# Softplus tail as the larger of a log and a silu, with a new set-up and a new order of work

## The chip, the cores and the metric

One NeuronCore of a Trainium2 chip runs the whole kernel. The metric is device time of one execution in microseconds. Three runs of the kernel before gave 1391.89, 1392.12 and 1397.72; their median is 1392.12 us.

## The reference

The input `x` is 16 sequences of 512 rows of 128 numbers, all float32. A Mamba block and then a gated feed-forward block are applied, each between two layer norms and with a residual:

```
x = x + layernorm(mamba(layernorm(x)))
x = x + layernorm(ffn(layernorm(x)))

mamba(x):  xn = layernorm(x) * norm_w + norm_b;   x_ssm, z = split(xn @ W_in)
           x_conv = silu(causal depthwise conv of 4 taps over x_ssm + conv_b)
           dt_low, B, C = split(x_conv @ W_x)            # 64, 16 and 16 columns
           delta = softplus(dt_low @ W_dt + b_dt);   A = -exp(A_log)
           h_t = exp(delta_t * A) * h_{t-1} + delta_t * B_t * x_conv_t
           y_t = sum over 16 states of h_t * C_t, + D * x_conv_t
           return x + (y * silu(z)) @ W_out
ffn(x):    h = silu(x @ w1 * s1) * (x @ w2 * s2);  h = gelu(h @ h1 * hs1)
           h = gelu(h @ h2 * hs2);                 return h @ w3 * s3
```

The inner width of the Mamba block is 256 and that of the feed-forward block 512. The inputs are spread so that `delta` runs over many orders of magnitude. softplus(v) is computed as relu(v) + log(1 + u) with u = exp(-|v|); the second term is called the tail here. For a very small u, 1 + u is rounded to 1 in float32 and the log gives 0, so the tail needs another form there.

## The kernel before, in words

Channels or hidden units lie on the 128 partitions and time lies along the free axis, so a [128, 512] tile is one sequence of one chunk of channels. The 256 inner channels are two chunks; with 16 states a batch has 32 scan chunks, numbered q = 2n + c for state n and channel chunk c.

The recurrence is spread over four engines. ScalarE (ACT) writes the decay exp(delta * A) of chunk q into one of three PSUM banks, `ring[q % 3]` (`decays`, L332). GpSimd (POOL) multiplies `du` = delta * x_conv by the broadcast row B of state n, both channel chunks in one instruction, into one of eight `state` slots (`inputs`, L607). VectorE (DVE) runs the scan over time in place in the ring bank (`scans`, L767) and multiplies the result by the row of C back into the slot (`products`, L780). TensorE (PE) adds the 16 states of a batch into PSUM (`units`, L989). A decay must wait until DVE has taken the product of three chunks earlier out of the bank, and an input until PE has added the slot's state of eight earlier. The rows of B and C are written to DRAM (`store_rows`) and read back, broadcast to all partitions, in eight groups of two states with two buffers each (`b_groups`, `c_groups`); all DMAs are issued by SP's queue.

Each engine has its own list, `step(s)`, written out by hand, which is run for every batch: at step i the scans of batch i are mixed with the projections of batch i + 1, the feed-forward of batch i - 1 and the end of batch i - 2. `all_steps` writes the first and last steps out one by one (from i = -2 to i = 18) and loops over the rest, two steps to an iteration. An engine takes its instructions strictly in this order and stops at each wait on a semaphore. Work beside the scans uses three more PSUM banks, `work[0..2]`; which use goes to which bank is fixed by constants, and the extra arguments of PE's functions name the release to wait for.

The tail of softplus before (shapes 128x1024, both chunks at once): ACT takes u = exp(-|v|) (`softplus_exp`), its scaled square (`softplus_square`, L463) and log(1 + u) into `du` (`softplus_log`, L473). DVE then makes a short series of u from the square (`series`, L833), a mask of u < 2^-8 (`small`, L842), copies the series over the log where the mask is set (`take_series`, L848), adds the relu (`deltas`, L857) and multiplies by x_conv (`delta_u`, L865). The decays and inputs of the next batch wait for the last two.

ScalarE finds Exp, Ln, Silu and Gelu in different tables, which are loaded by ACT_TABLE_LOAD; loads are placed ahead of the activation that needs one, and `exp_table` loads by hand the one table that has both Exp and Ln. Before the change it is called once.

At the start, SP loads `x_in` of batch 0 and 23 constants. All engines wait for all of them (`consts_loaded`). The weights w1, w2 and h2 are split into a rounded upper part (ACT, L591) and the rest (POOL, L740); DVE finds the largest rest (`weights_lower`), and PE chooses one of two programs by it, one that leaves out the products with the rest if all are zero. Only then do the steps begin on PE.

## Time and profile before

| | before |
|---|---|
| median of 3 runs, us | 1392.12 |
| the profiled execution, us | 1392.0 |
| its span from the first to the last instruction, us | 1389.9 |
| busy share: PE, DVE, ACT, POOL | 78%, 85%, 80%, 67% |
| mean granted clock of PE, share of full | 0.924 |
| DMA moved, MB | 152.95 |

The profiled execution took 1392.0 us, of which 1389.9 lie between its first and its last instruction; the remaining 2.1 us are not seen by the rows. A group of the profile is all instructions of one line, engine, operation and shape: its count, its busy time in total, the mean length of one, then the time that the engine sat idle just before them and what ended that. Instructions of an engine overlap by some tenths of a microsecond, so start-to-start distances are a little shorter than lengths.

### The profile page before, as it was taken

The numbers are of one execution on the slowest core, as the hardware profiler recorded it, in microseconds if no ns is written. First come the engines' busy times: TensorE is split into PE (matmuls) and PEld (weight loads), VectorE is DVE, ScalarE is ACT, GpSimd is POOL, SyncE is SP. The second block draws the span as 40 slices with busy tenths as digits, with TensorE's granted clock in tenths as the row PEclk, the third lists the DMA queues.
The fourth block names the chain that finished last, engine by engine and source line by source line (L and its number), as shares of the span: only waits on it lengthen the run. The fifth ranks groups of instructions, "written<-read, shape, count | busy, mean of one in ns | idle before, by whom it ended". The sixth has DMA issues, their size and how long they took to land. (4 is left out here: it accounts for less than half of the span.)

```text
span 1389.9 us, 18855 instructions
## 1 busy us (share of the span) xinstructions
PE 1087.3 (78%) x4673; PEld 696.8 (50%) x4673; DVE 1177.9 (85%) x1754; ACT 1107.7 (80%) x1481; POOL 932.7 (67%) x855
## 2 busy tenths in 40 slices
PE   0646887888888888988788898888879888886856
PEld 0334555554646555454645555454545546464533
DVE  1299898998999999899999998998998999899820
ACT  1555898988798898889889897988888898987732
POOL 3376767868686767858676784867677586857422
PEclk9875999999999999999999999999999999998978
DMA  3243332424243342433333242334324242433200
GB/s 124 70 152 124 121 109 91 162 77 146 91 137 110 126 133 66 156 103 110 132 121 115 89 148 91 121 116 136 101 103 140 84 140 97 129 120 125 68 0 17
DMA packets 66323, 152.95 MB, mean 110 GB/s; under 512 B 6896, under 2 KB 32176, under 8 KB 65968
## 3 DMA queue, kind: packets, MB, share of 16 engines
q1 hardware_dynamic: 66224, 151.93, 33.3%
q14 instruction: 73, 0.60, 0.2%
q8 instruction: 26, 0.43, 0.1%
HBM read 146.67 MB, written 5.24 MB: 109 GB/s over the span
## 5 line engine op out<-in xcount | busy, mean ns | idle before, releaser
L607 POOL TENSOR_TENSOR state<-du,b_wide 128x1024 f32<-128x1024 f32 x256 | 598.6, 2369 | 203.6 <-DVE du L865 176.8
L767 DVE TENSOR_TENSOR_SCAN ring<-ring,state 128x512 f32<-128x512 f32 x512 | 615.4, 1220 | 66.9 <-ACT ring L332 61.4
L332 ACT ACTIVATE ring<-delta,a_neg 128x512 f32<-128x512 f32 x512 | 340.4, 683 | 61.4 <-DVE state L780 58.3
L780 DVE TENSOR_TENSOR state<-ring,c_wide 128x512 f32<-128x512 f32 x512 | 343.2, 682 | 5.1
L989 PE MATMUL y<-ident,state 128*128 128x128 f32 x2048 | 269.9, 287 | 33.3 <-DVE state L780 33.3
L989 PEld LDWEIGHTS y<-ident,state 128*128 128x128 f32 x2048 | 248.2, 149 | 77.3 <-DVE state L780 53.7
L1004 PE MATMUL work<-hid_a,h 128*128 128x512 f32 x512 | 247.2, 640 | 15.9 <-DVE hid_a L876 15.9
L332 ACT ACT_TABLE_LOAD x136 | 174.5, 1283 | 9.4 <-DVE state L780 7.0
L1004 PEld LDWEIGHTS work<-hid_a,h 128*128 128x128 f32 x512 | 103.7, 205 | 151.3 <-issue 128.6
L715 POOL TENSOR_TENSOR hid_b_lo<-whole,hid_b_hi 128x512 fp32r<-128x512 f32 x64 | 81.2, 1269 | 76.6 <-ACT whole L510 45.4
L1027 PE MATMUL work<-hid_b_hi,h_hi 128*128 128x512 f32 x256 | 78.0, 427 | 57.3 <-ACT hid_a L532 29.8
L1079 PE MATMUL work<-xn_t,w_conv 128*128 128x512 f32 x256 | 119.1, 608 | 3.6 <-ACT z_gate L407 3.6
L1027 PE MATMUL work<-xf_hi,w_hi 128*128 128x512 f32 x128 | 64.0, 500 | 50.8 <-ACT whole L495 38.0
L1027 PEld LDWEIGHTS work<-hid_b_hi,h_hi 128*128 128x128 f32 x256 | 45.0, 195 | 79.3 <-issue 72.8
L1079 PEld LDWEIGHTS work<-xn_t,w_conv 128*128 128x128 f32 x256 | 50.3, 197 | 54.2 <-issue 52.3
L1027 PE MATMUL work<-hid_b_lo,h_hi 128*128 128x512 f32 x256 | 77.2, 427 | 0.0
L532 ACT ACTIVATE hid_a<-work,hs 128x512 f32<-128x512 f32 x64 | 40.8, 687 | 34.2 <-PE work L1027 34.0
L510 ACT ACTIVATE whole<-work,hs 128x512 f32<-128x512 f32 x64 | 43.9, 686 | 29.8 <-PE work L1004 29.4
L1027 PEld LDWEIGHTS work<-xf_hi,w_hi 128*128 128x128 f32 x128 | 27.0, 211 | 81.0 <-issue 46.5
L510 ACT ACT_TABLE_LOAD x46 | 59.0, 1283 | 1.7 <-DVE hid_a L876 0.9
L1027 PEld LDWEIGHTS work<-hid_b_lo,h_hi 128*128 128x128 f32 x256 | 52.5, 205 | 13.1
L1004 PE MATMUL work<-hid_a,w 128*128 128x512 f32 x128 | 58.0, 596 | 0.8 <-ACT hid_a L532 0.8
(105 smaller groups left out, 1471.2 us busy)
## 6 DMA issues: line engine op xcount, KB each, us to landing
b_wide<-bc_rows SPq DMA_DIRECT2D x128, 512.0 KB, 4.3
c_wide<-bc_rows SPq DMA_DIRECT2D x128, 512.0 KB, 4.0
x_in<-in_x SPq DMA_DIRECT2D x16, 256.0 KB, 4.6
x_res<-in_x SPq DMA_DIRECT2D x16, 256.0 KB, 4.5
out<-out_t SPq DMA_DIRECT2D x16, 256.0 KB, 4.4
h<-in_h SPq DMA_DIRECT2D x1, 1024.0 KB, 5.2
state<-in_h SPq DMA_DIRECT2D x1, 1024.0 KB, 5.7
bc_rows<-dbl SPq DMA_DIRECT2D x16, 64.0 KB, 4.5
```

Source lines behind the costliest of these rows:

```text
L332: nc.scalar.activation(ring[q % RING][:, :], delta[:, s.slot(ahead), c, :], ACT.Exp, scale=a_neg[:, c, n:n + 1]).then_inc(decay_ready, 1)
L510: nc.scalar.activation(whole[:, o % 2, :], work[SECOND[o]][:, :], ACT.Gelu, scale=hs1[:, o:o + 1]).then_inc(g1_ready, 1)
L532: nc.scalar.activation(hid_a[:, o, :], work[THIRD[o]][:, :], ACT.Gelu, scale=hs2[:, o:o + 1]).then_inc(g2_ready, 1)
L607: nc.gpsimd.tensor_tensor(state[:, n % H_SLOTS, :, :], du[:, s.slot(ahead), :, :], b_wide[:, g % B_SLOTS, k:k + 1, :].to_broadcast([P, DC, ...
L715: nc.gpsimd.tensor_tensor(hid_b_lo[:, o, :], whole[:, o % 2, :], hid_b_hi[:, o, :].bitcast(F32), ALU.subtract).then_inc(lo_ready, 1)
L767: nc.vector.tensor_tensor_scan(ring[q % RING][:, :], ring[q % RING][:, :], state[:, n % H_SLOTS, c, :], 0.0, ALU.mult, ALU.add).then_inc(s ...
L780: nc.vector.tensor_tensor(state[:, n % H_SLOTS, c, :], ring[q % RING][:, :], c_wide[:, g % B_SLOTS, k, :], ALU.mult).then_inc(prod_ready, 1)
L989: done = mm(y_ps[c][:, t, :], rows[:, c, t * P:(t + 1) * P], ident[:, :], is_transpose=True, start=first and t == 0, stop=last, skip_group ...
L1004: done = mm(bank[:, :], w[:, k, o * P:(o + 1) * P], rows[:, k, :], start=k == 0, stop=k == HC - 1)
L1027: done = mm(bank[:, :], w[name][:, k, o * P:(o + 1) * P], rows[:, k, :], start=part == 0 and k == 0, stop=part == len(parts) - 1 and k == ...
L1079: done = mm(work[CONV[c]][:, :], w_conv[:, k, c * P:(c + 1) * P], xn_t[:, k:k + SEQ], start=k == 0, stop=k == TAPS - 1)
```

## The change

The tail becomes max(log(u + 1 - 2^-23), -2 * silu(-u)). The log's bias is a little below one, so that the log is not above the true value where u is tiny; -2 * silu(-u) = 2u / (1 + exp(u)) is close to u there, and is below the log for larger u. ACT computes a Silu where it computed the square, and DVE takes the larger of the two in one scalar_tensor_tensor, where it had three instructions.

```diff
-SERIES = 2.0 ** -8
-SQUARE_SCALE, SQUARE_BIAS, SERIES_REST = 3.0 ** -0.5, -0.75 * 3.0 ** -0.5, 13.0 / 16.0
+LOG_BIAS = 1.0 - 2.0 ** -23
...
-                    nc.scalar.activation(sp_abs[:, :, :], sp_u[:, :, :], ACT.Square, scale=SQUARE_SCALE,
-                                         bias=square_bias[:, 0:1]).then_inc(square_ready, 1)
+                    nc.scalar.activation(sp_abs[:, :, :], sp_u[:, :, :], ACT.Silu, scale=-1.0).then_inc(tail_ready, 1)
...
-                nc.scalar.activation(du[:, s.slot(ahead), :, :], sp_u[:, :, :], ACT.Ln, bias=1.0).then_inc(ln_ready, 1)
+                nc.scalar.activation(du[:, s.slot(ahead), :, :], sp_u[:, :, :], ACT.Ln, bias=log_bias[:, 0:1]).then_inc(ln_ready, 1)
...
-            def series(s, ahead):
...
-            def small(s, ahead):
...
             def take_series(s, ahead):
...
+                    dve.wait_ge(tail_ready, b + 1)
                     dve.wait_ge(ln_ready, b + 1)
...
-                    nc.vector.copy_predicated(du[:, s.slot(ahead), :, :], sp_u[:, :, :].bitcast(U32), sp_abs[:, :, :]).then_inc(series_done, 1)
+                    nc.vector.scalar_tensor_tensor(du[:, slot, :, :], sp_abs[:, :, :], -2.0, du[:, slot, :, :],
+                                                   ALU.mult, ALU.max).then_inc(series_done, 1)
```

The set-up is split. SP loads `x_in` and the 11 constants that the Mamba projections need (`early`); ACT's own queue issues the weights to be split and A_log (`weights`, 4 loads) and then the rest (`late`, 8). DVE takes the statistics of batch 0 before it waits for any constant. ACT's copies and POOL's subtractions of the split stand at the head of step -1, ahead of xh of batch 0; DVE's reduces and the sign of A stand at the head of step 0, behind `delta_u` of batch 0. PE runs steps -2 and -1 before it reads the largest rest, and chooses the program from step 0 on.

```diff
+            def weights_upper():
+                act.wait_ge(weights_loaded, WEIGHTS)
+                for n in stage:
+                    nc.scalar.activation(hi[n][:, :, :], stage[n], ACT.Copy).then_inc(w_hi, 1)
+                exp_table()
+                nc.scalar.activation(a_neg[:, :, :], a_neg[:, :, :], ACT.Exp).then_inc(a_exp, 1)
...
+            for to, source in weights:
+                act.dma_start(to, source).then_inc(weights_loaded, 16)
+            for to, source in late:
+                act.dma_start(to, source).then_inc(late_loaded, 16)
...
+                if s.fixed and s.i == 0:
                     weights_lower()
+                    lower_largest()
```

The order of every engine's step is new, and so are the banks of `work` and their releases. A step now begins where `delta_u` of its batch is done. On ACT, `exp_table` is called by hand ahead of the decays after each group of gelus or silus:

```diff
+                decays(s, 0, range(0, 3))
+                second_gelus(s, -2, range(0, 3))
+                exp_table()
+                decays(s, 0, [3])
+                gated_rows(s, -1, [0])
+                decays(s, 0, [4])
+                gated_rows(s, -1, [1])
+                decays(s, 0, [5])
                 normed_rows(s, 1)
+                decays(s, 0, [6, 7])
+                second_gelus(s, -2, [3])
+                z_silus(s, 1, [0])
+                exp_table()
+                decays(s, 0, [8, 9])
+                o1_normed(s, -1)
+                decays(s, 0, [10])
                 result(s, -2)
+                decays(s, 0, [11, 12])
                 z_silus(s, 1, [1])
                 x_conv_silus(s, 1, [0, 1])
+                exp_table()
+                decays(s, 0, [13])
+                copy_x_dbl(s, 1)
+                decays(s, 0, [14])
                 upper_rows(s, -1)
+                decays(s, 0, [15])
+                gates(s, -1, [0, 1])
+                exp_table()
+                decays(s, 0, [16])
+                softplus_abs(s, 1, [0])
+                decays(s, 0, [17])
+                softplus_relu(s, 1, [0])
+                decays(s, 0, [18])
                 finish(s, -2)
+                decays(s, 0, [19])
                 gates(s, -1, [2, 3])
+                exp_table()
+                decays(s, 0, [20])
+                softplus_abs(s, 1, [1])
+                decays(s, 0, [21])
+                softplus_exp(s, 1)
+                decays(s, 0, [22])
+                softplus_log(s, 1)
+                decays(s, 0, [23])
                 first_gelus(s, -1, [0])
                 first_gelus_upper(s, -1, [0])
+                exp_table()
+                decays(s, 0, range(24, 27))
+                softplus_tail(s, 1)
+                exp_table()
+                decays(s, 0, [27])
+                softplus_relu(s, 1, [1])
+                decays(s, 0, [28, 29])
...
+                exp_table()
+                decays(s, 0, [30])
+                skips(s, 1, [0, 1])
+                decays(s, 0, [31])
```

The "..." near its end stands for first_gelus and first_gelus_upper of chunks 1, 2 and 3. DVE's new step is, in words: products and scans 29 to 31 of the batch before, scans 0 and 1, then scans and products 0 to 28 one or two apart. Between them stand: gate 0 after product 0 and gate 1 after product 1; `add_residual` before product 5; `o1_stats` after scan 6; `x2_stats` after scan 10; `lower_rows` after product 12; `result_stats` after product 14; gated products 0 to 3 after scans 16, 17, 18 and 19; `pre_stats` (two batches ahead) after scan 21; `take_series` after scan 27, `deltas` after product 27 and `delta_u` after product 28.

POOL's new step: inputs 0 and 1, xh of the next batch, inputs 2 and 3, the last addition of batch i - 3, inputs 4 and 5, the root of o1, input 6, `add_x`, input 7, the root of x2 and its rows, the outer norm of the next batch, input 8, the root of fin, inputs 9 to 14, the first subtraction of hid_b_lo, `pre_root`, input 15, the other three subtractions. SP's: C 1, B 2 and 3, the store of the result, C 2, B 4, C 3, `load_residual`, B 5, `store_rows` of the next batch, C 4 and 5, B 6 and 7, `load_x` (two batches ahead), C 6, then B 0, C 7, B 1 and C 0, where B 0, B 1 and C 0 are of the next batch.

PE's new step, as far as `lower_rows` depends on it:

```diff
+                    units(s, -1, [14])
+                    third_layer(s, -2, 1, (g1hi_ready, -2, HC, 2))
+                    units(s, -1, [15])
+                    third_layer(s, -2, 2, (g1hi_ready, -2, HC, 4))
+                    gated_turn(s, -1, 0, (g2_ready, -2, HC, 1), (relu_ready, 0, DC, 1))
+                    turn_normed(s, 1, (g2_ready, -2, HC, 3), (relu_ready, 0, DC, 2))
+                    add_skip(s, 0)
+                    gated_turn(s, -1, 1, (g2_ready, -2, HC, 2), (dbl_ready, 0, 1, 1))
+                    units(s, 0, [0])
                     project_out(s, -1, (ygts_ready, -1, DC, 1))
+                    third_layer(s, -2, 3, (ygts_ready, -1, DC, 2), (g2_ready, -2, HC, 2))
+                    w_gate(s, 1, 0, (o1_ready, -1, 1, 1), (relu_ready, 0, DC, 1))
+                    last_layer(s, -2, (g2_ready, -2, HC, 4))
+                    w_in(s, 1, 0, (xn_ready, 1, 1, 1))
+                    w_gate(s, 1, 1, (zgate_ready, 1, 2, 1))
+                    w_in(s, 1, 1, (yf_ready, -2, 1, 1), (ygts_ready, -1, DC, 2), (dbl_ready, 0, 1, 1))
+                    turn_result(s, -2, (xconv_ready, 1, DC, 1), (g2_ready, -2, HC, 3))
+                    project_x(s, 1, (xconv_ready, 1, DC, 2))
+                    turn_rows(s, -1, (dbl_ready, 1, 1, 1), (yf_ready, -2, 1, 1))
```

Behind it follow the first and second layers of batch i - 1 mixed with units 1 to 13 and `w_delta` of the next batch, and third_layer 0.

## Rows read from the trace of the kernel before

**Rows 1.** The page: busy time and share of each engine, with instructions.
```profile
PE 1087.3 (78%) x4673; PEld 696.8 (50%) x4673; DVE 1177.9 (85%) x1754; ACT 1107.7 (80%) x1481; POOL 932.7 (67%) x855
```

**Rows 2.** One line, L865 (`delta_u`): shortest, median, longest; first and last start.
```profile
L865 DVE TENSOR_TENSOR du<-delta,x_conv x16: 1202/1208/1230, 63.9 to 1239.9; 128x1024 f32<-128x1024 f32 x16
```

**Rows 3.** Busy us of each engine (instructions) in two stretches between starts of L865.
```profile
126.44:1239.94 1113.50, 931.64 (x4063) 597.49 (x4064) 1025.55 (x1511) 971.44 (x1293) 802.34 (x725) 0.94 0.35 116
1239.94:1389.90 149.96, 99.78 (x415) 64.95 (x413) 81.27 (x143) 77.32 (x112) 68.05 (x63) 0.86 0.16 53
```

**Rows 4.** Waits of DVE from 126.4 to 1239.9: total us, times, longest.
```profile
DVE ring L767 <- ACT ring L332: 53.5, 66, 3.0
```

**Rows 5.** Groups of DVE from 126.4 to 1239.9: the softplus tail.
```profile
L833 DVE SCALAR_TENSOR_TENSOR sp_abs<-sp_abs,sp_u 128x1024 f32<-128x1024 f32 x14 | 39.2, 2798 | 0.0
L848 DVE COPY_PREDICATED du<-sp_u,sp_abs 128x1024 f32<-128x1024 uint32 x14 | 18.0, 1286 | 0.0
L842 DVE TENSOR_SCALAR sp_u<-sp_u 128x1024 uint32<-128x1024 f32 x14 | 9.5, 677 | 0.3 <-ACT du L473 0.3
```

**Rows 6.** L833 over the span; one L833 and POOL beside it; POOL's subtraction.
```profile
L833 DVE SCALAR_TENSOR_TENSOR sp_abs<-sp_abs,sp_u x16: 1211/2806/3252, 57.5 to 1230.3; 128x1024 f32<-128x1024 f32 x16
...
671.93 3.25 DVE L833 SCALAR_TENSOR_TENSOR sp_abs<-sp_abs,sp_u 128x1024 f32<-128x1024 f32 x1
...
667.03 7.08 POOL L607 TENSOR_TENSOR state<-du,b_wide 128x1024 f32<-128x1024 f32 x3
...
L715 POOL TENSOR_TENSOR hid_b_lo<-whole,hid_b_hi 128x512 fp32r<-128x512 f32 x64 | 81.2, 1269 | 76.6 <-ACT whole L510 45.4
```

**Rows 7.** Groups of ACT from 126.4 to 1239.9: first and last load group, Square.
```profile
L332 ACT ACT_TABLE_LOAD x125 | 160.4, 1283 | 9.0 <-DVE state L780 6.8
...
L532 ACT ACT_TABLE_LOAD x14 | 18.0, 1283 | 2.9 <-PE work L1027 2.7
...
L463 ACT ACTIVATE sp_abs<-sp_u,square_bias 128x1024 f32<-128x1024 f32 x14 | 16.1, 1151 | 0.5
```

**Rows 8.** DVE in order of time (start us, length us): scan, product, scan.
```profile
643.60 1.22 DVE L767 TENSOR_TENSOR_SCAN ring<-ring,state 128x512 f32<-128x512 f32 x1
644.85 0.69 DVE L780 TENSOR_TENSOR state<-ring,c_wide 128x512 f32<-128x512 f32 x1
645.46 1.22 DVE L767 TENSOR_TENSOR_SCAN ring<-ring,state 128x512 f32<-128x512 f32 x1
```

**Rows 9.** ACT in order of time: two silus, then the next decays.
```profile
713.65 1.27 ACT L495 ACTIVATE whole<-work,s 128x512 f32<-128x512 f32 x2
...
716.23 1.30 ACT L332 ACTIVATE ring<-delta,a_neg 128x512 f32<-128x512 f32 x2
```

**Rows 10.** DMA issues: KB each, median us from issue to landing.
```profile
b_wide<-bc_rows SPq DMA_DIRECT2D x128, 512.0 KB, 4.3
```

**Rows 11.** The start in order of time: DVE, then POOL.
```profile
18.05 1.23 DVE L973 TENSOR_TENSOR w_conv<-du 128x1024 f32<-128x1024 f32 x1 [17.12 <-DMA state<-in_h]
...
28.41 2.29 DVE L888 TENSOR_REDUCE lo_max<-h_lo 128x1 f32<-128x2048 f32 x1 [7.53 <-POOL w_lo L740]
...
31.91 0.16 DVE L891 TENSOR_REDUCE lo_row<-lo_max 128x1 f32<-128x3 f32 x1
...
67.69 1.23 DVE L767 TENSOR_TENSOR_SCAN ring<-ring,state 128x512 f32<-128x512 f32 x1 [2.54 <-POOL state L607]
...
21.44 4.50 POOL L740 TENSOR_TENSOR h_lo<-state,h_hi 128x2048 fp32r<-128x2048 f32 x1 [21.00 <-ACT h_hi L591]
...
32.59 1.75 POOL L658 TENSOR_SCALAR xh<-x_in,nmean,r 128x128 f32<-128x128 f32 x4 [0.22 <-POOL r L652]
```

**Rows 12.** PE in order of time: last_layer, project_out, w_in (of channel chunk 0).
```profile
683.92 3.60 PE L1004 MATMUL work<-hid_a,w 128*128 128x512 f32 x8
...
693.49 2.05 PE L1054 MATMUL work<-w_out,yg_t 128*128 128x128 f32 x16 [0.77 <-ACT yg_t L343]
...
696.24 3.60 PE L1079 MATMUL work<-xn_t,w_conv 128*128 128x512 f32 x8
```

More of the change, by code:

```diff
@@ L65, in stand, with all_steps @@
     engine.sem_inc(passed, 1)
-def all_steps(engine, step):
-    for i in range(-AHEAD, LOOP_FROM):
+def all_steps(engine, step, first=-AHEAD):
+    for i in range(first, LOOP_FROM):
         step(Step(i // 2, i % 2))
@@ L794, in pre_stats @@
             def pre_stats(s, ahead):
-                if s.has(ahead):
+                if s.has(ahead) and not (s.fixed and s.i == -AHEAD):
                     dve.wait_ge(x_loaded, (s.i + ahead + 1) * 16)
@@ L935, in step @@
+                scans(s, 0, [13])
+                products(s, 0, [12])
+                lower_rows(s, -1)
+                scans(s, 0, [14])
+                products(s, 0, [13])
+                scans(s, 0, [15])
+                products(s, 0, [14])
+                result_stats(s, -2)
+                products(s, 0, [15])
+                scans(s, 0, [16])
                 gated_products(s, -1, [0])
-                products(s, 0, [9])
-                scans(s, 0, [10])
+                products(s, 0, [16])
@@ L958, in step @@
+                scans(s, 0, [20])
+                products(s, 0, [20])
+                scans(s, 0, [21])
+                pre_stats(s, 2)
                 scans(s, 0, [22])
[L959 removed]
+                products(s, 0, [21])
                 scans(s, 0, [23])
[L961 removed]
+                products(s, 0, [22, 23])
                 scans(s, 0, [24, 25])
```

336 lines of the change are left out of this document (142 added, 194 removed).

## The prediction

> **What bounds the kernel now.** I read the busy times first. VectorE (DVE) leads with 85% of the span, ScalarE (ACT) follows with 80% [rows 1]; the mean hides a start and an end, so I cut the span where a batch becomes ready: L865 (`delta_u`) runs once per batch, 16 times, from 63.9 to 1239.9 [rows 2]. The stages: 63.93 us to the first L865, 62.51 us to the second, 1113.50 us for the next 14 batches, 149.96 us from the last L865 to the end [rows 2, 3]. The 14 batches are the kernel: 1113.50/14 = 79.54 us each. DVE is busy 1025.55/14 = 73.25 of these, idle 6.29; ACT 69.4 busy, POOL 57.3. So DVE sets the period, with ACT 4 us behind it. The waits of DVE there say who holds it up: 53.5 us, 3.8 a batch, go to a decay that ACT has not delivered [rows 4], the rest to many small ones. A new order can attack only these 6.3 us; a cheaper tail attacks the 73.25. The chain of waits reaches back only some 50 us and says nothing of the loop.
>
> **The softplus tail on DVE.** Out go the series (L833, mean 2.80 us in the loop), the comparison (L842, 0.68) and the predicated copy (L848, 1.29): 4.76 us a batch [rows 5]. In comes one scalar_tensor_tensor, 128x1024, both inputs in SBUF: the very form of L833. L833 took 1.21 to 3.25 us [rows 6]. The 3.25 us one began at 671.93 while POOL ran three input products from 667.03 to 674.11, and ended 1.07 after them, about the length of the shortest [rows 6]. So the work is 1.21 and the rest is waiting for POOL. Bounds for the new one: 1.21 and 3.25. In the new order POOL reaches its last input product (unit 15) just before it, so I take 1.7, nearer the low row. Net: 73.25 - 4.76 + 1.7 = 70.2 us busy a batch.
>
> The Trainium skill has a rule for this (SBUF — State Buffer, Who interferes with whom): a VectorE instruction with two SBUF inputs and a GpSimd instruction that reads SBUF exclude each other for the whole instruction, and whoever issues first wins. The rows above agree (a wait up to POOL's end, then the full 1.2). It speaks against the new order: today `deltas` and `delta_u` run while POOL waits for L865; afterwards POOL's unit 15 and its three hid_b_lo subtractions fall beside them. Taken at its worst it gives the time of rival C.
>
> **ACT.** Square (1.15 us) becomes a Silu over the same 1024 elements; the nearest row is Square's own, so I put it at no change (0.1 either way in a batch would be lost in ACT's 4 us of room) [rows 7]. Table loads: in the loop 18 a batch (six groups from 125 down to 14, 251 in 14 batches) of 1.28 us each [rows 7]. In the new step I count 8 for exp, 4 for gelu, 5 for silu = 17: Ln needs none of its own now, the Silu tail brings two. Net -1.4 us a batch of ACT, off the path by itself. A gain at no cost: the exp load is now issued ahead of the decay's wait instead of behind it; of the 9.0 us that ACT idled ahead of those loads, 6.8 were a wait for DVE (0.5 a batch).
>
> **The order.** What the new order is worth can't be read from a row, so I walk one step with the rows' cadences: a scan followed by its own product 1.25, product 0.61 (0.08 less than its 0.69, by overlap), other scan 1.12 (1.22 less as much) [rows 8]; decay 0.65; two Silus and the load behind them 2.58 [rows 9]. t=0 is product 29, after `delta_u`. ACT may run three chunks ahead (three ring banks), which is 3x1.86 = 5.6 us of DVE less the chunk in hand, so a block of loads and gelus over some 4 us reaches DVE. DVE then waits: 0.4 at scan 3 (gelu load, three gelus, exp load: 4.6); 0.5 at scan 8 (gelu, silu and exp load with two activations: 5.3); 0.8 at scan 13 (z and conv silus); 1.4 at `lower_rows`, which now stands behind conv silu, `project_x`, `copy_x_dbl`, `turn_rows`, `upper_rows`; 0.4 at scan 16; 0.7 at the third gated product; 0.8 at scan 24; 0.5 at scan 27 (Silu tail); 0.7 at scans 30 and 31 (load, six gelus, load: 6.7, but three DVE passes over 1024 elements lie beside it). Sum 6.2, back at product 29 at t=75.2, with the tail at 1.2; at 1.7 it is 75.7. One adds hand-over times that such a walk misses (0.3): **76.0 us**, or 3.54 less than now. So I expect DVE's idle time to stay near 6 us and the gain to be its removed work.
>
> Moved with it, at no cost in the walk: SP's queue. C group 1 goes out when the last product is done (t=4.4) and, with the median 4.3 us of landing [rows 10], is there by 9, five us before product 4. B group 6 goes out behind C 5 (product 15, t=41) and inputs 8 and 9 (t=45), and lands about when POOL wants it (49.7). `store_rows`, `load_x` and `load_residual` follow in the same queue and each has 15 us or more; if one blocks SP, B 6 is first to be late. POOL now waits for `result_stats` (t=40.7) before input 9 (done 45.0, scan 18 at 46.4): 1.4 us of cover, the thinnest. PE gets a serial stretch, taken up in rival B.
>
> **Start.** Now everything waits for the last of 23 loads at 18.05; POOL splits the weights from 21.44 until DVE can reduce them at 28.41, then comes `pre_root`, xh starts at 32.59, the first scan is at 67.69 [rows 11]. New: statistics and `pre_root` of batch 0 come first, weights come by ACT's own queue. POOL's 7.0 us of splitting still stands ahead of xh; with weights at 13 (between 9, two landings of [rows 10], and today's 18) and 1.9 of ACT copy (21.44 less 18.05, less 1.5 for a table load and a short exp), POOL ends at 21.9 and xh starts there, 10.7 earlier. Given back: about 1 for exp and silu loads on the way to `delta_u`, and the reduces of the split (28.41 to 32.07, 3.7) that now stand between `delta_u` and the first decay, some 2 beyond POOL's first input (2.4). Net -8, bounds 0 to -15.
>
> **End.** The last batch's own scans shorten by about 7 (no next batch, same lead). Behind them the FFN chain of batch 15 runs alone; the exp loads are now unconditional, so four extra loads (a pair around `finish`, a pair between the gelus) and `finish` itself fall on it: +5. Net -2, bounds -9 to +7.
>
> **Sum**, against the profiled execution (1392.0; the median of the runs is 1392.12, so the same): -8 (start) -3 (first full batch: 4.76 - 1.7) -14x3.54 = -49.6 -2 (end) = -62.6: **1329 us**. Its own range is 1305 to 1350 (period 74.6 to 77.5).
>
> **Rivals.**
> A. The order gains nothing and the tail keeps waiting for POOL: 73.25 - 4.76 + 2.8 = 71.3, idle 6.3, period 77.6. 14x1.94 = 27, and -8 -2 -2: 1353. For it: ACT is at 68 of 76 us and bound to DVE by three banks; idle time of the kind in rows 4 is hard to remove. Against: in the walk fewer scans are directly followed by their own product. Chance 0.25.
> B. Slower. PE becomes a serial chain ahead of `lower_rows`. Between gated rows and `turn_rows` PE now does, in order and each released by the step before: project_out 2.05, third_layer, w_gate, last_layer 3.60, w_in 3.60, w_gate, w_in 3.60, turn_result, project_x, turn_rows [rows 12]; with third_layer and project_x at half a last_layer, w_gate at 0.9 and a turn at 0.8 (from w_in and project_out by their columns) about 20 us, with some eight hand-overs to ACT, DVE or POOL between; DVE stands at `lower_rows` for what it is late. In the walk it is late by 1.4. Start, first batch and end bring 13, so it decides at a period of 80.5, 4.5 us later; if each hand-over costs 0.7 more (ACT in a table load when PE's result comes) it is 5.6 later: 81.6, +29 - 13 = 1408. Against: today DVE loses only 2.5 a batch (6.3 - 3.8) to all waits but those for decays, so such hand-overs are cheap. Chance 0.10.
> C. POOL and DVE exclude each other at `take_series`, `deltas` and `delta_u`: at most 2.04 (3.25 - 1.21) and twice a subtraction's 1.27 [rows 6], 4.6 a batch, of which 0.5 is in my sum: period 80.1, 1387; half of it 78.0, 1358. For it: rows 6. Against: DVE may be first, then POOL waits, which costs nothing. Chance 0.10, half of it within no change.
> That the change doesn't do what it says would show as an unchanged L833 group; no chance of its own.
>
> **Numbers.** Forecast 0.55, A 0.25, B 0.10, C 0.10. Range for 8 in 10: from a period of 74 (14x5.54 = 78, and 13: 1301) to C's upper part: 1300 to 1374. The measurement tells apart 0.5%, about 7 us. Faster: 0.55+0.25+0.05 = 0.85; same 0.05; slower 0.10.
>
> **What would show it.** One 128x1024 tail instruction near 1.2 to 1.7 us where three were; L865 starts 76 us apart; DVE busy near 70 and idle near 6 a batch; 17 loads a batch; first scan near 60; last L865 to the end near 148. Wrong if L865 starts lie 79 or more apart, if `xf_lo` waits several us for `xf_hi`, or if the new tail takes 2.8.

## The result, and the profile after

The changed kernel takes 1314.05 us (median of 4 runs, 1313.08 to 1316.18) against 1392.22 of the kernel before beside it (1391.89 to 1397.72): a ratio of 0.943 [0.940, 0.946]. The forecast was 1329 with a range of 1300 to 1374, so the time lies in the range, 15 us below the forecast. The gain, however, came in the main from another place than the forecast gave: from the order more than from the tail.

The page after (answers to [rows 1]), then the starts of `delta_u` (now L885, answers to [rows 2]), then the 14 batches and the end (answers to [rows 3]; the third number from the right is TensorE's mean granted clock, where 1.00 is its upper level of 2.4 GHz and 0.50 its lower one of 1.2):

```profile
PE 1060.7 (81%) x4673; PEld 674.9 (51%) x4673; DVE 1127.8 (86%) x1722; ACT 1125.8 (86%) x1497; POOL 944.7 (72%) x855
```
```profile
L885 DVE TENSOR_TENSOR du<-delta,x_conv x16: 1211/1806/1823, 59.1 to 1161.0; 128x1024 f32<-128x1024 f32 x16
```
```profile
124.75:1161.01 1036.26, 898.68 (x4036) 571.11 (x4037) 978.86 (x1483) 944.50 (x1272) 812.46 (x727) 0.97 0.37 125
1161.01:1313.20 152.19, 107.84 (x446) 70.43 (x444) 80.93 (x143) 105.27 (x137) 71.62 (x66) 0.88 0.17 55
```

The four stages of the profiled span, in us before and after: to the first `delta_u` 63.93 and 59.11 (-4.8); to the second 62.51 and 65.64 (+3.1); the next 14 batches 1113.50 and 1036.26 (-77.2, a period of 79.54 and 74.02); from the last one to the end 149.96 and 152.19 (+2.2). The sum is -76.7, which is the difference of the spans, 1389.9 and 1313.2. So the loop gave everything and the two ends together nothing. In a period VectorE is busy 978.86/14 = 69.92 us (before 73.25) and idle 4.10 (before 6.29): of the 5.52 us a batch, 3.33 are less work and 2.19 less waiting.

What VectorE waits for after, in the same 14 batches (answers to [rows 4]; total us, times, longest):

```profile
DVE ring L799 <- ACT ring L331: 28.6, 56, 1.0
DVE bn_pre L783 <- DMA x_in<-in_x: 7.1, 5, 2.3
DVE xf_lo L859 <- ACT xf_hi L481: 6.4, 14, 1.8
DVE z_gate L824 <- PE y L1020: 4.8, 7, 0.7
```

The wait for decays fell from 53.5 to 28.6 us. The tail (answers to [rows 5, 6]) is one instruction of 1.206 us that never met GpSimd; `delta_u` met it instead. The groups of these 14 batches:

```profile
L885 DVE TENSOR_TENSOR du<-delta,x_conv 128x1024 f32<-128x1024 f32 x14 | 24.7, 1768 | 0.0
...
L877 DVE TENSOR_TENSOR delta<-delta,du 128x1024 f32<-128x1024 f32 x14 | 16.9, 1210 | 0.0
...
L867 DVE SCALAR_TENSOR_TENSOR du<-sp_abs,du 128x1024 f32<-128x1024 f32 x14 | 16.9, 1206 | 0.0
```

### The profile page after: what moved, and what is told of

Read it like the earlier page. It is cut to its first block and busy times, and to the rows that moved or that the text cites. A ratio compares the mean times of both kernels' runs of the same rounds, so it can differ in the third digit from the quotient of the medians.

```text
span 1313.2 us, 18840 instructions
## 1 busy us (share of the span) xinstructions
PE 1060.7 (81%) x4673; PEld 674.9 (51%) x4673; DVE 1127.8 (86%) x1722; ACT 1125.8 (86%) x1497; POOL 944.7 (72%) x855
## 5 line engine op out<-in xcount | busy, mean ns | idle before, releaser
L799 DVE TENSOR_TENSOR_SCAN ring<-ring,state 128x512 f32<-128x512 f32 x512 | 622.4, 1222 | 38.3 <-ACT ring L331 37.4
L632 POOL TENSOR_TENSOR state<-du,b_wide 128x1024 f32<-128x1024 f32 x256 | 600.9, 2368 | 30.4 <-DVE du L885 10.5
L331 ACT ACTIVATE ring<-delta,a_neg 128x512 f32<-128x512 f32 x512 | 345.2, 685 | 71.1 <-DVE state L812 64.4
L1020 PE MATMUL y<-ident,state 128*128 128x128 f32 x2048 | 268.3, 283 | 18.3 <-DVE state L812 18.3
L1020 PEld LDWEIGHTS y<-ident,state 128*128 128x128 f32 x2048 | 243.3, 146 | 73.3 <-DVE state L812 38.6
L1035 PE MATMUL work<-hid_a,h 128*128 128x512 f32 x512 | 236.6, 612 | 37.9 <-ACT delta L449 36.4
L320 ACT ACT_TABLE_LOAD x149 | 191.2, 1283 | 19.4 <-DMA skip<-in_skip 16.8
L740 POOL TENSOR_TENSOR hid_b_lo<-whole,hid_b_hi 128x512 fp32r<-128x512 f32 x64 | 94.5, 1486 | 121.4 <-ACT hid_b_hi L520 104.3
L1035 PEld LDWEIGHTS work<-hid_a,h 128*128 128x128 f32 x512 | 96.8, 196 | 155.7 <-issue 153.6
L1110 PEld LDWEIGHTS work<-xn_t,w_conv 128*128 128x128 f32 x256 | 49.6, 194 | 54.4 <-issue 53.1
L644 POOL TENSOR_SCALAR ve_fin<-mv_fin 128x4 f32<-128x4 f32 x16 | 3.2, 198 | 73.6 <-DVE mv_fin L788 73.6
```

The costliest lines, as they stand in the source:

```text
L320: nc.scalar.preload_act_table_set("natural_log_exp_and_others")
L331: nc.scalar.activation(ring[q % RING][:, :], delta[:, s.slot(ahead), c, :], ACT.Exp, scale=a_neg[:, c, n:n + 1]).then_inc(decay_ready, 1)
L632: nc.gpsimd.tensor_tensor(state[:, n % H_SLOTS, :, :], du[:, s.slot(ahead), :, :], b_wide[:, g % B_SLOTS, k:k + 1, :].to_broadcast([P, DC, ...
L740: nc.gpsimd.tensor_tensor(hid_b_lo[:, o, :], whole[:, o % 2, :], hid_b_hi[:, o, :].bitcast(F32), ALU.subtract).then_inc(lo_ready, 1)
L799: nc.vector.tensor_tensor_scan(ring[q % RING][:, :], ring[q % RING][:, :], state[:, n % H_SLOTS, c, :], 0.0, ALU.mult, ALU.add).then_inc(s ...
L1020: done = mm(y_ps[c][:, t, :], rows[:, c, t * P:(t + 1) * P], ident[:, :], is_transpose=True, start=first and t == 0, stop=last, skip_group ...
```

## The experiments

The questions: how much is the tail, how much the order, and by what? The table holds what is worked out from each run's trace: the period over 14 batches, VectorE's busy and idle time in it (from the stretch between the second and the last `delta_u`), and ScalarE's waits for TensorE in it (sum of its waits there, over 14). The ratio is to the kernel before, run again beside it, with its 95% interval. Each period is that of one trace; the times of the kernel before spread from 1389.99 to 1407.88 us beside one group of runs, over 1 us a batch, so some tenths between two rows decide nothing alone.

| kernel | time us | ratio | period | DVE busy | DVE idle | ACT waits for PE |
|---|---|---|---|---|---|---|
| before | 1392.22 | 1 | 79.54 | 73.25 | 6.3 | 6.6 |
| after | 1314.05 | 0.943 [0.940, 0.946] | 74.02 | 69.92 | 4.1 | 2.3 |
| tail_only | 1438.92 | 1.031 [1.025, 1.036] | 82.23 | 70.07 | 12.2 | 7.1 |
| tail_early | 1391.85 | 0.994 [0.990, 0.999] | 79.67 | 70.11 | 9.6 | 7.0 |
| order_old_tail | 1330.29 | 0.953 [0.950, 0.957] | 74.79 | 71.77 | 3.0 | 1.7 |
| auto_loads | 1308.13 | 0.936 [0.931, 0.941] | 74.01 | 69.94 | 4.1 | 2.2 |
| tail_beside_pool | 1320.16 | 0.946 [0.942, 0.949] | 74.20 | 70.39 | 3.8 | - |
| tail_no_table | 1302.45 | 0.931 [0.925, 0.937] | 73.25 | 70.59 | 2.7 | 1.5 |
| gelu_later | 1471.47 | 1.050 [1.043, 1.057] | 85.10 | 74.48 | 10.6 | 6.4 |
| old_longer | 1455.36 | 1.040 [1.032, 1.049] | 83.37 | 73.31 | 10.1 | 10.2 |
| new_longer | 1345.61 | 0.960 [0.953, 0.966] | 75.99 | 70.02 | 6.0 | 4.9 |
| early_reduce_auto | 1307.26 | 0.935 [0.928, 0.941] | 73.98 | 69.92 | 4.1 | 2.4 |
| smaller_of | 1293.12 | 0.923 [0.916, 0.929] | 73.44 | 70.57 | 2.9 | 1.6 |
| new_start | 1276.09 | 0.911 [0.905, 0.917] | 73.28 | 70.53 | 2.8 | 1.6 |

**tail_only: the new tail in the old order.** The kernel before, with the larger-of where the predicated copy stood, and the Silu at the head of ScalarE's step.

```diff
             def step(s):
+                softplus_tail(s, 0)
                 second_gelus(s, -2, range(0, 4))
...
-                softplus_square(s, 1)
...
-                small(s, 0)
...
-                series(s, 1)
```

> The kernel before with the new tail alone: old order, old set-up, old start; the Silu stands just ahead of the second gelus, so it adds one table load a batch (18 to 19), and the larger-of is taken by DVE where the predicated copy stood, when POOL is waiting for L865. Theory 1 (removed DVE work becomes time one for one): the tail takes 1.21 us, DVE work falls by 3.55 a batch, period 79.5 to 76.0, time near 1392 - 14 x 3.55 - 4 = 1338 (1332 to 1346). Rival (ACT and the ring hold DVE back, so that DVE's idle grows by what its work loses): period 78 or more, time 1365 or more. If the whole gain of the change is the tail: 1320 or less.

Theory 1 falls: the kernel is slower than before, not 50 us faster. In order of time, ScalarE's decay 29 and Silu, and VectorE's larger-of (start us, length us; the bracket is the idle time ahead and what ended it):

```profile
784.91 0.69 ACT L330 ACTIVATE ring<-delta,a_neg 128x512 f32<-128x512 f32 x1
...
786.91 1.06 ACT L462 ACTIVATE sp_abs<-sp_u 128x1024 f32<-128x1024 f32 x1
...
788.00 1.23 DVE L833 SCALAR_TENSOR_TENSOR du<-sp_abs,du 128x1024 f32<-128x1024 f32 x1 [5.71 <-ACT sp_abs L462]
```

The tail ends on ScalarE behind decay 29, and VectorE stands before its larger-of for 5.7 us. VectorE has 3.2 us less work in a batch and the period is 2.7 longer. Is that only the Silu's place?

**tail_early: the same tail, early.** The log directly behind the exp, the Silu between decays 27 and 28.

```diff
-                softplus_tail(s, 0)
...
+                exp_table()
...
                 softplus_exp(s, 1)
+                softplus_log(s, 1)
                 softplus_relu(s, 1, [0])
-                decays(s, 0, [27, 28])
-                softplus_log(s, 1)
+                decays(s, 0, [27])
+                softplus_tail(s, 1)
+                decays(s, 0, [28])
```

> The kernel before with the new tail alone, as in tail_only, but its log directly behind the exp and its Silu between decays 27 and 28 (in tail_only the log follows decay 28 and the Silu decay 29, and VectorE waited 5.2 us a batch for it); the table of exp and log is loaded by hand once ahead of the softplus, so the log has no load of its own. Theory 1 (tail_only lost only because its last activation came late): the wait falls to 1 us or less, period 77-78.5, time 1365-1385. Theory 2 (in the old order ScalarE has no room for a Silu and its loads, wherever it stands): 1405 or more.

Between the two theories. The wait is gone (VectorE stands 0.0 us before its larger-of), and yet the time hardly differs from before: the ratio is 0.994, and its ten runs spread from 1381.10 to 1401.48 us. The traced spans are 1388.8 and 1389.9; what was won ahead of the loop (the second `delta_u` is at 122.3, before at 126.4) is mostly lost again in it and behind it. The stretch of 14 batches, columns as in [rows 3]:

```profile
122.30:1237.70 1115.40, 934.83 (x4059) 597.80 (x4060) 981.47 (x1483) 969.92 (x1293) 801.99 (x725) 0.94 0.35 116
```

VectorE does 1025.55 - 981.47 = 44 us less than in [rows 3], and the stretch is 1.9 us longer. In the mean of the loop all the work that the tail saves turned into idle time, 6.3 to 9.6 us a batch. That does not make VectorE's work free, for the batches of this stretch differ much. Two of them, with the same work on VectorE (70.3 us):

```profile
278.76:358.05 79.29, 66.06 (x294) 41.42 (x293) 70.29 (x108) 69.63 (x94) 57.81 (x53) 0.96 0.37 117
847.33:922.49 75.16, 62.74 (x284) 40.02 (x283) 70.30 (x109) 69.14 (x93) 57.81 (x53) 0.98 0.39 123
```

They differ in TensorE's clock, and above all in where it falls (below). The Trainium skill (Perfetto Trace Analysis, Identifying the Most-Contended Engine) takes the engine with the highest occupancy for the bottleneck, to be worked on first. In the mean of the loop the run differs: VectorE was that engine, busy 92% (73.25 of 79.54), and 3.1 us a batch taken off it were worth nothing there; batches like the second one agree.

**order_old_tail: the new order with the old tail.** `series`, `small` and the predicated copy stand together where the larger-of stood, the scaled square where the Silu stood.

```diff
-                softplus_tail(s, 1)
-                exp_table()
+                softplus_square(s, 1)
...
+                series(s, 1)
+                small(s, 1)
                 take_series(s, 1)
```

> The changed kernel with the old tail (Square, series, mask, predicated copy), the three DVE instructions one after the other where the larger-of stands; new order, new set-up and hand-written exp loads stay, the Silu tail's two loads fall away. Theory 1: DVE works 1.21 + 0.68 + 1.29 - 1.21 = 2.0 us more a batch (less some 0.2 of overlap), idle stays near 4.1, period 74.0 to 75.8, time 1314 + 15 x 1.8 = 1341 (1334 to 1350), so the order alone is worth some 50 us. Rival A (the order is worth nothing, the gain is the tail): 1380 or more. Rival B (ACT sets the period, and is relieved by 2.5 us here): 1325 or less.

The order alone brings most of the gain, more than the expected number. Its stretch:

```profile
127.30:1174.40 1047.10, 910.85 (x4046) 579.44 (x4047) 1004.73 (x1512) 911.82 (x1248) 820.57 (x728) 0.96 0.37 124
```

A period of 1047.10/14 = 74.79: the order gives 4.75 us a batch. Of these, 1.48 are busy time (the series takes 1.206 us here, not 2.80, since it no longer meets GpSimd's input products), and 3.25 idle time. The new tail then gives 0.78 more: 1.85 of work, less 1.07 that come back as idle time. So, with the order taken first, 4.75 of the loop's 5.52 us are the order.

**What held the old order?** In the trace of before, one wait for a decay of 1.6 to 3.0 us stands out, in nine of the 14 batches, and it can be followed back over three engines. TensorE's second feed-forward layer, ScalarE's load and first gelu, VectorE's scan:

```profile
721.31 13.60 PE L1004 MATMUL work<-hid_a,h 128*128 128x512 f32 x24 [0.99 <-DVE hid_a L876]
...
723.78 1.28 ACT L510 ACT_TABLE_LOAD   x1
...
728.08 0.69 ACT L510 ACTIVATE whole<-work,hs 128x512 f32<-128x512 f32 x1 [3.01 <-PE work L1004]
...
731.61 3.46 DVE L767 TENSOR_TENSOR_SCAN ring<-ring,state 128x512 f32<-128x512 f32 x3 [2.98 <-ACT ring L332]
```

"DVE <- ACT" in [rows 4] is thus often "ACT <- PE": ScalarE stands in its queue before a gelu, and the decays stand behind it. And TensorE is late there because its clock is low. The first 3.4 us of this layer in the batch above, then in another batch:

```profile
721.31:724.71 3.40, 3.40 (x4) 1.50 (x5) 3.33 (x4) 3.02 (x5) 3.40 (x2) 0.50 0.58 192
403.39:406.79 3.40, 3.40 (x8) 1.60 (x9) 3.33 (x4) 2.96 (x5) 3.40 (x2) 1.00 0.58 199
```

At the lower level TensorE does four matmuls in that time, at the upper one all eight of the first chunk. The layer's 24 matmuls take 12.2 to 13.6 us in nine batches, whose first chunk runs at the lower level, and 10.5 in the other five; the nine waits of ScalarE for the first gelu (20.8 us in all) are in just these nine batches. Ahead of the fall above TensorE had been busy 6.1 of 10.9 us (from 710.0 on), waiting for ScalarE's silus. The mean period by that level, in the 12 batches between the first and the last of the 14 (which run fewer instructions), with the number of batches:

| kernel | first chunk at the upper level | at the lower level |
|---|---|---|
| before | 78.96 (3) | 80.19 (9) |
| tail_early | 75.77 (2) | 81.03 (10) |
| old_longer (below) | 82.20 (7) | 84.78 (5) |
| order_old_tail | 74.93 (12) | - |
| after | 74.47 (12) | - |

At the upper level the tail alone shortens the old order's period by 3.2 us, as much as VectorE's work falls; at the lower one it is 0.8 longer, and 10 batches of the 12 are such. By this reading tail_early gained nothing because TensorE ran its second layer slowly in most batches, not because VectorE's work was free. It rests on few batches of one trace each, and no run held the clock still; of the two outer batches the first agrees (76.88 for 79.02) and the last does not (76.65 for 75.87). In the new order the clock falls elsewhere, or only on the layer's last chunks (5 batches of after). At the upper level the new order with the old tail is 4.0 us shorter than before, so the clock is the smaller part of its gain: by an estimate from the table, 0.8 us a batch (1.23 in nine batches of 14).

The two gelu groups of ScalarE in the 14 batches of before, then of after:

```profile
L510 ACT ACTIVATE whole<-work,hs 128x512 f32<-128x512 f32 x56 | 38.4, 686 | 21.2 <-PE work L1004 20.8
...
L532 ACT ACTIVATE hid_a<-work,hs 128x512 f32<-128x512 f32 x55 | 34.8, 687 | 22.6 <-PE work L1027 22.4
```
```profile
L509 ACT ACTIVATE whole<-work,hs 128x512 f32<-128x512 f32 x56 | 38.4, 686 | 9.2 <-POOL hid_b_lo L740 8.9
...
L531 ACT ACTIVATE hid_a<-work,hs 128x512 f32<-128x512 f32 x52 | 33.7, 686 | 10.0 <-PE work L1058 9.7
```

**gelu_later: moving the gelu away from the wait.** ScalarE alone, in the order of before.

```diff
-                decays(s, 0, range(13, 16))
+                decays(s, 0, range(13, 18))
                 first_gelus(s, -1, [0])
                 first_gelus_upper(s, -1, [0])
-                decays(s, 0, range(16, 19))
+                decays(s, 0, range(18, 20))
```

> The kernel before with one thing moved: on ScalarE the first group of gelus stands two decays later (behind decay 17, not 15), and the decays between it and the second group are two, not three. In the trace of before ScalarE idles 20.8 us in 14 batches ahead of its first gelu for TensorE's second FFN layer, 22.4 ahead of the second gelus for the third layer, and VectorE's longest waits for a decay (1.6 to 3.0 us, once a batch) stand right behind the first. Theory 1 (what the new order gains is above all these hidden waits for TensorE, passed on by ScalarE through the three ring banks): the 20.8 us go, VectorE's wait for decays falls from 53.5 to some 25 us, the period from 79.5 to 77.5-78, time 1362-1372. Theory 2 (ScalarE's own work is the limit there, a gelu moved back only pushes the softplus activations back): VectorE waits elsewhere instead, 1385-1400.

Both theories miss: 1471 us, slower than before. In the batch shown ScalarE's first gelu waits no longer, but the one of the last chunk and TensorE's `project_x` do, and VectorE's waits come later and twice; its waits for decays sum to 103.9 us in the 14 batches, for 53.5 before:

```profile
768.05 0.69 ACT L510 ACTIVATE whole<-work,hs 128x512 f32<-128x512 f32 x1
...
776.99 3.50 PE L1102 MATMUL work<-x_conv,w_x 128*96 128x512 f32 x4 [2.92 <-ACT hid_b_hi L521]
...
780.26 2.35 DVE L767 TENSOR_TENSOR_SCAN ring<-ring,state 128x512 f32<-128x512 f32 x2 [2.60 <-ACT ring L332]
...
783.96 0.69 ACT L510 ACTIVATE whole<-work,hs 128x512 f32<-128x512 f32 x1 [0.82 <-PE work L1004]
...
787.40 1.23 DVE L767 TENSOR_TENSOR_SCAN ring<-ring,state 128x512 f32<-128x512 f32 x1 [1.90 <-ACT ring L332]
```

So the wait is not a hole that can be filled by something else: two decays later (about 3.7 us at VectorE's cadence) made the period 5.6 us longer. Some of that can be TensorE's clock, which fell from 0.94 to 0.91 in this loop; the two are not separated. A second theory formed from this: the gelu is a link of a chain, and each batch runs through a chain over TensorE, ScalarE and VectorE that is as long as the period.

**old_longer and new_longer: one link made longer.** TensorE computes the first chunk of the second feed-forward layer twice, in the kernel before and in the kernel after.

```diff
+                    if o == 0:
+                        whole_layer(work[SECOND[o]], h1, hid_a, o)
                     whole_layer(work[SECOND[o]], h1, hid_a, o).then_inc(l2_ready, 1)
```

> The kernel before, whose TensorE computes the first chunk of the second FFN layer twice (eight matmuls more, one chunk takes 3.4 us in the trace; nothing else is changed). Theory 1 (the old loop's period is the length of a chain through TensorE, ScalarE and the three ring banks, and VectorE's 73 us of work fit beneath it): the whole 3 to 4 us come through, period 82-84, time 1425-1455. Theory 2 (VectorE's work sets the period, TensorE is off the path): ScalarE's wait for the layer grows but the period by under 1 us, 1392-1406.

> The kernel after with the same chunk computed twice. Theory 1 (the new order left that chain some slack, and VectorE's work sets the period): period 74.0 to 74.6, time 1314-1323. Theory 2 (the new order is bound by the same chain, only shortened): 1345 or more.

The stretch of new_longer, then that of old_longer:

```profile
124.90:1188.70 1063.80, 940.47 (x4148) 591.79 (x4149) 980.26 (x1484) 943.47 (x1272) 812.63 (x727) 0.97 0.36 122
```
```profile
127.10:1294.30 1167.20, 980.74 (x4174) 621.83 (x4175) 1026.40 (x1512) 971.82 (x1293) 802.84 (x725) 0.94 0.34 111
```

In the old order TensorE's (980.74 - 931.64)/14 = 3.5 us more work come through in full: the period grows by 3.83, ScalarE's waits for TensorE by 3.6, VectorE's work not at all (73.31). At one level of the clock it is the same (82.20 for 78.96). That is theory 1 in its number, and the layer is on the path; but VectorE's work does not simply fit beneath the chain, as at the upper level the tail's 3.1 us less of it came through as well. In the new order the period grows by 1.97, between the two theories: the new order has some slack there, about 1.5 us, not the 3.5 that theory 1 gave it. So that link is near the path in the new order too; how long the chain is there was not measured.

**tail_no_table: what the Silu's table costs.** The kernel after with an Identity in place of the Silu and no load behind it. It leaves out the silu of the tail, so its softplus is another function.

```diff
-                    nc.scalar.activation(sp_abs[:, :, :], sp_u[:, :, :], ACT.Silu, scale=-1.0).then_inc(tail_ready, 1)
+                    nc.scalar.activation(sp_abs[:, :, :], sp_u[:, :, :], ACT.Identity, scale=-0.5).then_inc(tail_ready, 1)
...
                 softplus_tail(s, 1)
-                exp_table()
```

> The kernel after, whose tail on ScalarE is an Identity with scale -0.5 in place of the Silu, so that it needs no table, and without the exp load behind it: softplus loses its larger-of (part of the computation is changed), VectorE's instructions stay. The new order with the old tail left VectorE idle 3.03 us a batch, with the new one 4.10. Theory 1 (the 1.07 more are the two loads that the Silu brings, 2.57 us of ScalarE a batch): 15 loads a batch, idle near 3.1, period 73.0, time 1298-1303. Theory 2 (it is where the larger-of stands, not the loads): period 73.8-74.1, 1309-1316.

The idle time falls from 4.1 to 2.7 and the period to 73.25: 0.77 us for the two loads. Theory 1 holds, a little beyond its number in idle time (3.1) and short of it in the period (73.0), because VectorE's busy time rose by 0.67: `deltas` now comes while GpSimd makes its subtractions and takes 2.1 us for 1.21.

**auto_loads: the exp loads behind their waits again** (all but one by hand removed).

> The changed kernel with the exp loads placed automatically, that is behind the decay's wait for DVE, but for the one of the third pair of gates, which stays by hand so that exp and log share it: 17 loads a batch as before. Theory 1 (a load ahead of the wait is hidden in it): ACT loses what it idled ahead of such loads in the kernel before, 0.5 us a batch, and where DVE waits for that decay it passes on: time 1314 + 8 = 1322 (1317 to 1330), DVE idle 4.1 to 4.6 a batch. Rival (in the new order ACT comes late to those decays, their banks are free long before): no change, 1312 to 1316.

The time is below both expectations. The period is 74.01, to 0.01 that of after, as the rival had it: loads ahead of the wait are worth nothing in the loop. The 5.2 us of its span come from the two ends (-2.0 to the second `delta_u`, -3.2 behind the last), where the unconditional loads stood (behind the last `delta_u` 20 exp loads in after, 6 here).

**tail_beside_pool: the larger-of ahead of products 25 and 26**, beside GpSimd's last input product.

> The changed kernel with the larger-of moved ahead of products 25 and 26, three DVE instructions earlier, where POOL's last input product (704.76 to 707.11 in the changed kernel's trace, the tail would begin at 706.0) still runs. Theory 1 (DVE instructions with two SBUF inputs wait for POOL's running one): the tail's median grows from 1.21 to 2.0 to 2.5 us; DVE waited 0.35 for decay 27 there, so the period grows by 0.5 to 1.0 and the time to 1322 to 1329. Rival (the old series was slow for another reason, its own form or place): the tail stays at 1.21 and the time at 1310 to 1316.

The group of the larger-of in its 14 batches:

```profile
L867 DVE SCALAR_TENSOR_TENSOR du<-sp_abs,du 128x1024 f32<-128x1024 f32 x14 | 24.8, 1770 | 0.0
```

It takes 1.77 instead of 1.21 us, so it does wait for GpSimd, but less than was expected. The period of the trace grows by 0.18, a third of that; the time, 1320.16 us, lies between the two theories.

**early_reduce_auto, smaller_of, new_start: what else the runs pointed to.** VectorE's reduces ahead of batch 0; then no Silu at all, the smaller of u and a log with a bias a little above one; then another start.

```diff
-                if s.fixed and s.i == 0:
+                if s.fixed and s.i == -AHEAD + 1:
                     weights_lower()
```
```diff
-LOG_BIAS = 1.0 - 2.0 ** -23
+LOG_BIAS = 1.0 + 2.0 ** -23
...
-                softplus_tail(s, 1)
...
-                    nc.vector.scalar_tensor_tensor(du[:, slot, :, :], sp_abs[:, :, :], -2.0, du[:, slot, :, :],
-                                                   ALU.mult, ALU.max).then_inc(series_done, 1)
+                    nc.vector.scalar_tensor_tensor(du[:, slot, :, :], sp_u[:, :, :], 1.0, du[:, slot, :, :],
+                                                   ALU.mult, ALU.min).then_inc(series_done, 1)
```
```diff
             for to, source in early:
                 sp.dma_start(to, source).then_inc(early_loaded, 16)
+            for to, source in weights:
+                sp.dma_start(to, source).then_inc(weights_loaded, 16)
...
                 both_norms(s, 1)
+                if first:
+                    outer_norm(s, 1)
+                    weights_lower()
```

> The kernel with automatic exp loads (auto_loads, 1308.1 us), and VectorE's reduces of the split weights with the sign of the decay rates moved ahead of batch 0 (they stood between the first delta_u and the first decay). Theory 1 (the first decays wait for them, 4.8 us in the trace of after): first scan 4-5 us earlier against the first delta_u, time 1303-1305. Theory 2 (the reduces wait for GpSimd's splitting there and hold up the first conv weights and statistics instead): first delta_u as much later, 1307-1310.

> early_reduce_auto (1307.3 us) without the Silu: the log's bias is 1 + 2^-23 and VectorE's one instruction takes the smaller of u and the log (in deltas near 0.0005 this is off by up to 2.4 parts in 10,000, less in larger ones). ScalarE loses 1.06 us and two loads a batch. Theory 1 (the two loads and the Silu are what the new tail cost VectorE in waits, as in tail_no_table, period 73.25): period 73.0-73.3, time 1293-1298. Theory 2 (nothing is left to gain below 74): 1304 or more.

> smaller_of with another start: the weights follow the early loads on SyncE's queue rather than share the DMA engines from ScalarE's, GpSimd norms batch 0 ahead of the split, ScalarE copies the weights behind the first z silu, VectorE reduces behind batch 1's statistics. Theory 1 (the first delta_u waits for the early loads, which land at 16.85 only because the weights share the DMA engines, and for 7 us of splitting ahead of xh): early loads by 12, xh some 15 us earlier, first delta_u near 43, time 13-15 us below smaller_of, about 1281. Theory 2 (the early loads land no sooner by themselves): only the splitting is saved, 6-8 us, about 1288.

early_reduce_auto: first to second `delta_u` takes 62.0 us, where auto_loads took 65.3, and the first comes no later (56.9 for 57.5), as theory 1 has it. But the time is theory 2's: the traced span is 4.4 shorter, the medians differ by only 0.9, within their spread. smaller_of meets theory 1 in its time (its period is 73.44, a little above the 73.3). new_start is 17 us below smaller_of, more than expected, and at 1276 the fastest kernel of this study: ratio 0.911. Its start, VectorE then GpSimd:

```profile
8.32 1.22 DVE L995 TENSOR_TENSOR w_conv<-du 128x1024 f32<-128x1024 f32 x1 [3.40 <-DMA skip<-in_skip]
...
9.82 1.76 POOL L668 TENSOR_SCALAR xh<-x_in,nmean,r 128x128 f32<-128x128 f32 x4 [0.22 <-POOL r L662]
```

The early loads have landed at 8.3 and xh starts at 9.8; in after these are 16.85 and 27.05 (below).

## Why the prediction was right in its time and wrong in its reasons

**What bounds the kernel: this step failed.** "So DVE sets the period" leaves out TensorE: eight matmuls more on it lengthen the old period by 3.83 us (old_longer), and in tail_early 3.1 us less of VectorE's work gave 79.67 for 79.54. Only in the batches whose second layer ran at TensorE's upper level did that work come through (75.77 for 78.96). And an order can attack more than "only these 6.3 us": with the old tail it took 1.48 us of busy time and 3.25 of waiting. The forecast counted the tail's saving in full and nearly nothing for the order; in the runs the order gives 4.75 us a batch, the tail in it 0.78. That the total lies only 15 us off is in part luck: the loop gave 27.6 us more than forecast (-77.2 for -49.6), the start, the first batch and the end 13.5 less. The rows could have shown it: [rows 4] was read as "ACT has not delivered", and the step from there to what ACT waited for, and at which clock, was left out.

**The tail on VectorE: right.** 1.206 us against 1.7 (bounds 1.21 and 3.25), VectorE busy 69.92 against 70.2. What the prediction feared for the tail (GpSimd beside it) came to `delta_u` instead: 1.77 us for 1.21. GpSimd's subtractions stand beside it, as rival C said, but for 0.56 us a batch and only there:

```profile
711.88 2.94 POOL L740 TENSOR_TENSOR hid_b_lo<-whole,hid_b_hi 128x512 fp32r<-128x512 f32 x2 [4.76 <-ACT hid_b_hi L520]
...
714.10 1.81 DVE L885 TENSOR_TENSOR du<-delta,x_conv 128x1024 f32<-128x1024 f32 x1
```

The Trainium skill's rule (SBUF — State Buffer, Who interferes with whom: an exclusive lock for the whole instruction) agrees: `delta_u` ends 1.09 us after GpSimd's two subtractions do, about its whole length alone.

**ScalarE: right in count, wrong in what it means.** 17 loads were forecast, 235/14 = 16.8 are there; the Silu takes 1.06 us for the square's 1.15. But "off the path by itself" fails: its two loads cost the period 0.77 us (tail_no_table). The "gain at no cost" of loads ahead of the wait is nothing (auto_loads).

**The order: the mis-sized term.** The walk gave 6.2 us of VectorE's waits a batch (5.8 idle time forecast in all); measured are 4.10. Its waits for decays were 4.1 in the walk and are 28.6/14 = 2.0; `xf_lo` waits 6.4/14 = 0.46 for its 1.4. The walk let nearly every block of loads reach VectorE; with ScalarE's waits for TensorE down from 6.6 to 2.3 us, about half of that does. Two small slips of the working change nothing here: with the forecast's ends a period of 74.6 gives 1310 us and not 1305, and one load less of 1.28 us is not 1.4.

**The start and the first batch: -8 and -3 forecast, -4.8 and +3.1 measured.** Rows of after, in order of time, tell why: the early loads land at 16.85, hardly before [rows 11], because the weights are loaded beside them by ScalarE's queue (new_start); xh (27.05, in [rows 11] 32.59) still stands behind the split; and the first decays stand behind the reduces:

```profile
16.85 1.23 DVE L1006 TENSOR_TENSOR w_conv<-du 128x1024 f32<-128x1024 f32 x1 [11.86 <-DMA skip<-in_skip]
...
27.05 1.75 POOL L683 TENSOR_SCALAR xh<-x_in,nmean,r 128x128 f32<-128x128 f32 x4
...
63.82 1.33 DVE L913 TENSOR_SCALAR a_neg<-a_neg 128x32 f32<-128x32 f32 x1
...
65.19 1.91 ACT L331 ACTIVATE ring<-delta,a_neg 128x512 f32<-128x512 f32 x3 [4.80 <-DVE a_neg L913]
...
65.92 1.23 DVE L799 TENSOR_TENSOR_SCAN ring<-ring,state 128x512 f32<-128x512 f32 x1 [0.57 <-ACT ring L331]
```

The first scan is at 65.92, for 67.69 before and "near 60" forecast. The prediction had the weights land at 13 and did not ask what they do to the early loads; new_start, where they follow in one queue, shows it.

**The end: -2 forecast, +2.2 measured.** Its +5 for the unconditional loads in the feed-forward chain of the last batch is of the right size (auto_loads is 3.2 us shorter there). What is left, about -1, stands against the -7 for the last batch's own scans: that term was too large.

**The rivals.** A (the order gains nothing) is the opposite of what the runs show. B's serial stretch on TensorE before `lower_rows` costs 0.46 us a batch; but its idea, that TensorE's work can stand on the path of every batch, was true of the kernel before. C's lock is there, at an eighth of its price.

**What stays open.** Which links close the old chain was read from rows (second layer, gelus, third layer, second gelus, last layer, then the next batch's last states on TensorE), and not tested link by link; nor was the new order taken apart into its moves. Why TensorE's clock falls on the second layer in the old order and seldom in the new one, and why a fall there costs 1.2 us in before and 5.3 in tail_early (where in 7 of the 10 batches it falls once more, around the output projection), the runs do not show.

## What to carry to other kernels

An engine that is busy 92% of a loop need not set its period alone: before a saving on it is counted, follow its largest wait back until it ends on an engine that waits for nobody, for "A waits for B" can be "B waits for C", and look at the clock that engine C was granted there. Compare single batches before a mean is explained: tail_early's mean says that the tail is worth nothing, its batches say 3.2 us or less than nothing. The tail was worth +2.7, +0.1 or -0.8 us a batch (period, by the mean) by the order that it stood in, so a change of both is tested as a table of two by two. Where a step is moved later and the wait ahead of it goes, look whether the period follows the step.

## What the hardware showed that was not expected

TensorE's clock fell to its lower level within a batch, for 3 to 7 us at a time in most batches, and in the kernel before ScalarE's first gelu waited in all nine batches with a fall on the first chunk of the second layer, and in none of the other five.

The lock between VectorE and GpSimd reaches small instructions too: the sign of 128x32 values (0.18 us in the kernel before, 0.17 in new_start) took 1.33 us at 63.82, while GpSimd made its first input products, and ended 0.02 us after them. And two DMA queues fed at once delayed the loads of the first here: the same early loads are all there at 16.85 us with the weights on a second queue and at 8.3 with the weights behind them on one queue, where the weights themselves are early enough for the split at 18.3 (in after 20.1).
